# Moving inverses, reads of maxima and a projection by quarters in a decoder kernel on one core

### What is the reference?

```python
x = _layernorm(x + _L0_attn_ref(x, ...))          # gated linear attention, a scan over the tokens
x = _layernorm(x + _L0_xattn_ref(x, ctx_1024, ...))
x = _layernorm(x + _L0_ffn_ref(x, ...))           # sigmoid(xr Wr) * (relu(xk Wk)^2 Wv)
...
scores = jnp.einsum('bqhd,bkhd->bhqk', Q, K) / jnp.sqrt(jnp.float32(HEAD_DIM))
attn = jax.nn.softmax(scores, axis=-1)
out = jnp.einsum('bhqk,bkhd->bqhd', attn, V).reshape(B, Sd, E)
return out @ W_o + b_o
```

### What does the change do?

- The inverse of the first three groups of every batch but the last moves from (slot, 2) to (next slot, 1), and the multiplication behind it from (slot, 3) to (next slot, 3). The fourth group of each batch and all of the last batch keep their places.
- ScalarE reads three of the four rows of maxima a quarter later: (3, 1), (6, 0) and (11, 0) in place of (3, 0), (5, 3) and (10, 3); in stage 1 the second of them stays at (5, 3). The transposes on TensorE stay where they were.
- The row of the third group goes to bank 1 in place of bank 0 in the stages from 2 on.
- The first half of the dense projection moves from (2, 2) to (2, 3).
- Bank 1 is no longer a spare for tiles of maxima in quarters 57 to 60 of stages 0 and 1.
- In the queue of DMAs the third group's gathering of heads moves behind the loads of keys and queries of the next batch.

```diff
--- before.py
+++ after.py
@@ -50,7 +50,7 @@
 
 SIDE_USES = {
     (0, 0): ("V0", "b", 2), (0, 1): ("V1", "b", 1), (1, 2): ("K0", "o", 2), (1, 3): ("K1", "o", 1),
-    (2, 0): ("var", "o", 0), (2, 2): ("y0", "f", 2), (3, 0): ("y1", "f", 1), (3, 2): ("gv0", "r", 0),
+    (2, 0): ("var", "o", 0), (2, 3): ("y0", "f", 2), (3, 0): ("y1", "f", 1), (3, 2): ("gv0", "r", 0),
     (4, 0): ("gy0", "o", 2), (4, 1): ("gy1", "o", 1), (4, 2): ("gv1", "r", 0),
     (5, 0): ("gg", "r", 2), (5, 1): ("gq", "r", 0), (5, 2): ("gk", "r", 1), (5, 3): ("t0", "f", 2),
     (6, 0): ("t1", "f", 0), (6, 1): ("gt0", "o", 1), (6, 2): ("gt1", "o", 2),
@@ -112,6 +112,29 @@
 
 TAIL = [("ty0", 0), ("ty1", 2), ("ty2", 3), ("ty3", 4), ("tt0", 1), ("tt1", 5), ("tr0", 6), ("tf0", 0),
         ("tr1", 2), ("tf1", 3), ("tw0", 4), ("tw1", 1)]
+
+SOON = ((0, 2), (0, 3))
+LATE = ((1, 1), (1, 3))
+
+
+def row_reads(s):
+
+    return {(3, 1): ("b", 1), (5, 3) if s == 1 else (6, 0): ("b", 2), (11, 0): ("b", 3), (15, 0): ("o", 0)}
+
+
+def group_ends(s):
+
+    inverted, normalised = {}, {}
+    b, f = stages(s)[2], stages(s)[3]
+    ends = [(1, f, NG - 1, SOON)] if f is not None else []
+    if b is not None:
+        ends += [(4 * g + 5, b, g, SOON if b == LAST else LATE) for g in range(NG - 1)]
+    for n, batch, g, (inverse, product) in ends:
+        inverted[n + inverse[0], inverse[1]] = (batch, g)
+        normalised[n + product[0], product[1]] = (batch, g)
+    return inverted, normalised
+
+
 FIRST_SUMS = {(14, 2): 0, (14, 3): 1, (15, 0): 2, (15, 2): 3}
 
 
@@ -122,13 +145,18 @@
         spare += [1, 2]
     if s == 0 and 36 <= quarter <= 38:
         spare += [0, 1]
-    if s == 0 and quarter >= 46 or s == 1 and quarter >= 54:
+    if s == 0 and (46 <= quarter <= 56 or quarter > 60) or s == 1 and (54 <= quarter <= 56 or quarter > 60):
         spare.append(1)
     if s == 2 and 13 <= quarter <= 20 or s == 3 and (quarter <= 10 or 13 <= quarter <= 20):
         spare.append(0)
     if s == 2 and quarter >= 28 or s == 3 and (13 <= quarter <= 21 or 26 <= quarter):
         spare.append(2)
     return [3, 4] + spare
+
+
+def row_bank(s, g):
+
+    return (1, 0, 1 if s >= 2 else 0)[g]
 
 
 def score_banks(s, quarter):
@@ -181,7 +209,7 @@
                     use(f"m{h}.{tile}", stage[which], oldest(max_banks(s, NT * n + i)))
                 if (n, i) in ROWS:
                     which, g = ROWS[n, i]
-                    use(f"mr{g}", stage[which], oldest(max_banks(s, NT * n + i)) if g == 3 else (1, 0, 0)[g])
+                    use(f"mr{g}", stage[which], oldest(max_banks(s, NT * n + i)) if g == 3 else row_bank(s, g))
                 if n % 4 == 1 and i == 0:
                     use(f"pv{n // 4}", stage["b"], 7)
     for name, bank in TAIL:
@@ -599,11 +627,13 @@
                     sp.wait_ge(*full_of("gz1", r))
                     sp.dma_start(xT[:, :, :], t["xT"][r + 1]).then_inc(xT_in, 16)
                 if b is not None and b < LAST:
-                    for g in range(3):
+                    for g in range(2):
                         heads_together(b, g)
                 if o is not None:
                     keys_in(o, 2)
                     queries_in(o, 2)
+                if b is not None and b < LAST:
+                    heads_together(b, 2)
             for h in range(2):
                 sp.wait_ge(x3_done, count(NT, LAST, 2 * h + 2))
                 sp.dma_start(out_v[LAST][:, 2 * h:2 * h + 2, :], y3[:, 2 * h:2 * h + 2, :]).then_inc(o_out, 16)
@@ -750,7 +780,7 @@
 
             def feed_forward(f, at):
 
-                if at == (2, 2):
+                if at == (2, 3):
                     for g in range(NG):
                         pe.wait_ge(dense[g], count(64, f, 64))
                     by_token("y0", f, OD, xwd, 0)
@@ -1394,6 +1424,8 @@
             for s in STEPS:
                 r, o, b, f, e = stages(s)
                 stage = {"r": r, "o": o, "b": b, "f": f, "e": e}
+                inverted, _ = group_ends(s)
+                reads = row_reads(s)
                 for n in range(H):
                     group = ((f, NG - 1) if n == 1 else (b, n // 4 - 1)) if n % 4 == 1 else (None, None)
                     for i in range(NT):
@@ -1409,10 +1441,10 @@
                             exp_tile(b, n, i)
                         if s == 0 and (n, i) == (0, 3):
                             first_sigmoid(1)
-                        if (n, i) in ROWS and stage[ROWS[n, i][0]] is not None:
-                            max_rows(stage[ROWS[n, i][0]], ROWS[n, i][1])
-                        if i == 2 and group[0] is not None:
-                            invert(*group)
+                        if (n, i) in reads and stage[reads[n, i][0]] is not None:
+                            max_rows(stage[reads[n, i][0]], reads[n, i][1])
+                        if (n, i) in inverted:
+                            invert(*inverted[n, i])
                         if n == 0 and i == 3 and b:
                             values_set(b)
             tail()
@@ -1816,6 +1848,7 @@
             for s in STEPS:
                 r, o, b, f, e = stages(s)
                 stage = {"r": r, "o": o, "b": b, "f": f, "e": e}
+                _, normalised = group_ends(s)
                 for n in range(H):
                     group = ((f, NG - 1) if n == 1 else (b, n // 4 - 1)) if n % 4 == 1 else (None, None)
                     for i in range(NT):
@@ -1832,8 +1865,8 @@
                                 max_tile(stage[which], h, tile)
                         if group[0] is not None and i == 1:
                             spread(*group)
-                        if group[0] is not None and i == 3:
-                            normalise(*group)
+                        if (n, i) in normalised:
+                            normalise(*normalised[n, i])
             tail()
 
 
```

### What did one profiled run look like?

How to read it: one execution, slowest core, us unless ns; L and a number is a source line. 1 busy time by engine, 2 the same in 40 slices (tenths; PEclk the granted TensorE clock), 3 DMA queues, 4 the chain that set the end, 5 groups by cost and what they waited for, 6 DMA issues and landing times.

```text
span 529.4 us, 6244 instructions
## 1 busy us (share of the span) xinstructions
PE 451.5 (85%) x1923; PEld 189.4 (36%) x1923; DVE 383.4 (72%) x642; ACT 292.3 (55%) x516; POOL 214.0 (40%) x213
## 2 busy tenths in 40 slices
PE   8998789889798858899888889888979878897984
PEld 3432434224232113353342323443423423233553
DVE  4988988674778985377997896797548579733285
ACT  3245351543656744645777656546876345688434
POOL 5569793820368970421679772422000011000000
PEclk9999999989989999999999989998989889899998
DMA  7666571521795223124944042220330510000011
GB/s 213 229 176 163 136 192 50 121 61 30 202 216 130 62 70 99 32 70 112 235 111 112 0 102 69 82 60 2 91 81 10 120 51 2 2 0 1 2 40 40
DMA packets 26511, 47.31 MB, mean 89 GB/s; under 512 B 5456, under 2 KB 16368, under 8 KB 26480
## 3 DMA queue, kind: packets, MB, share of 16 engines
q1 hardware_dynamic: 24512, 44.05, 31.7%
q10 hardware_dynamic: 1968, 2.88, 2.2%
HBM read 35.19 MB, written 9.96 MB: 85 GB/s over the span
## 4 chain that ended last, share of the span: by engine, by line
PE 27%; DVE 15%; ACT 10%; issue 4%; DMA 3%; SPq 1%; ACTq 0%; DVEq 0%
PE bank L635 9%; DVE MX L1583 6%; PE bank L696 5%; PE bank L621 4%; ACT PT L1193 4%; PE bank L682 3%; PE bank L673 3%; DMA QS<-mrow 2%; DVE W L1500 1%; DMA x1T<-OT 1%; ACT den L1205 1%; SPq L458 1%; PE bank L912 1%; DVE den L1589 1%; DVE st L1466 1%
## 5 line engine op out<-in xcount | busy, mean ns | idle before, releaser
L1583 DVE TENSOR_REDUCE MX<-bank 128x1 f32<-128x512 f32 x256 | 166.2, 681 | 98.2 <-PE bank L673 94.1
L1193 ACT ACTIVATE PT<-bank 128x512 f32<-128x512 f32 x256 | 146.3, 597 | 113.8 <-PE bank L682 104.0
L682 PE MATMUL bank<-QS,KS 99*128 99x512 bf16 x256 | 97.5, 394 | 17.1 <-ACT PT L1193 12.0
L673 PE MATMUL bank<-KS,QS 96*128 96x512 bf16 x240 | 91.5, 396 | 19.8 <-DVE MX L1583 18.5
L696 PE MATMUL bank<-PT,Vs 128*32 128x512 f32 x512 | 75.1, 661 | 7.7 <-ACT PT L1193 6.0
L1884 POOL TENSOR_TENSOR W<-qT,W 128x512 f32<-128x512 f32 x48 | 62.7, 1309 | 31.5 <-DVE W L1500 20.3
L682 PEld LDWEIGHTS bank<-QS,KS 99*128 99x128 bf16 x256 | 24.1, 99 | 110.8 <-issue 59.4
L1915 POOL TENSOR_TENSOR MP<-MX,zero 128x16 bf16<-128x16 f32 x15 | 3.9, 263 | 110.7 <-DVE MX L1583 77.2
L673 PEld LDWEIGHTS bank<-KS,QS 96*128 96x128 bf16 x240 | 23.8, 100 | 66.2 <-DVE MX L1583 39.9
L1870 POOL TENSOR_TENSOR W<-kT,W 128x512 f32<-128x512 f32 x32 | 43.8, 1372 | 6.7 <-ACT kT L1044 6.7
L1500 DVE TENSOR_TENSOR_SCAN W<-bank,W 128x512 f32<-128x512 f32 x32 | 38.7, 1210 | 0.2 <-ACT bank L1059 0.2
(11 more groups left out here) (218 smaller groups left out, 708.8 us busy)
## 6 DMA issues: line engine op xcount, KB each, us to landing
W<-v_rows SPq DMA_DIRECT2D x20, 512.0 KB, 10.2
k_parts<-parts SPq DMA_DIRECT2D x24, 128.0 KB, 2.4
KS<-k_parts SPq DMA_DIRECT2D x16, 192.0 KB, 3.6
q_parts<-parts SPq DMA_DIRECT2D x24, 128.0 KB, 2.4
QS<-q_parts SPq DMA_DIRECT2D x16, 192.0 KB, 3.6
cT<-in_cT SPq DMA_DIRECT2D x4, 512.0 KB, 3.5
xtok<-in_x SPq DMA_DIRECT2D x4, 512.0 KB, 10.4
W<-v_rows ACTq DMA_DIRECT2D x4, 512.0 KB, 5.9
```

What stands on the lines that cost most here:

```text
L673: pe.matmul(bank(n, b)[:, :], QS[0:NS, h, i * P:(i + 1) * P], KS[0:NS, h, :], start=True, stop=True).then_inc(filled(n, b), 1)
L682: pe.matmul(bank(name, b)[:, :], KS[0:NR, h, kt * P:(kt + 1) * P], QS[0:NR, h, :], start=True, stop=True).then_inc(filled(name, b), 1)
L1193: act.activation(PT[:, n % 2, j, :], bank(name, b)[:, :], ACT.Exp).then_inc(emptied(name, b), 1)
L1583: dve.tensor_reduce(MX[:, NT * h + i:NT * h + i + 1], bank(n, b)[:, :], AX.X, ALU.max).then_inc(emptied(n, b), 1)
```

### What were the times without the change?

| | before |
|---|---|
| median of 3 runs | 532.19 us |
| the profiled execution's own time | 532.64 us |
| its span in the trace | 529.4 us |
| TensorE busy (matmul) | 451.5 us, 85% |
| VectorE busy | 383.4 us, 72% |
| ScalarE busy | 292.3 us, 55% |
| GpSimd busy | 214.0 us, 40% |
| mean granted TensorE clock | 0.957 of full speed |

### Faster or slower?

The kernel now needs 1.2% less time.

The kernel after takes 525.42 us, the median of 20 runs from 519.97 to 527.26, against 532.28 us of 20 runs of the kernel before. The ratio is 0.9884, with a 95% interval from 0.9858 to 0.9909: 6.9 us less, faster, and within 2%. The profiled execution has a span of 519.5 us (529.4 before) and a granted TensorE clock of 0.963 (0.957 before); with 522.92 us it is the fifth fastest of its 20 runs, of which twelve had a granted clock of 0.951 to 0.954, so its readings of the clock are those of a quicker run than most.

What follows compares the result with a forecast made beforehand. Past its prologue the kernel was taken as bound by TensorE, with only its idle time to win. Gains of 4.3 + 2.8 + 4.0 = 11.1 us, of which 6 were kept, gave 526 us, range 518 to 533.

Steps and rivals of the forecast that it cites:

- a row of maxima in another bank: Feed-forward transposes (line 643) wait 6.4 us in three places; the row moves in two, so two thirds, 4.3 us, gained.
- the later dense projection: Projection waits 3.3 us in three places for gathered heads; a quarter (1.5 us) later, all but about 0.5 goes: 2.8 us.
- the later inverses and reads: On ScalarE, late inverses and reads remove waits; a third of TensorE's 12.0 us wait for exponentials at line 682, 4 us.
- the 5 us that were taken off the sum: Only 6 of the 11 us were kept, as VectorE takes some back and row DMAs' landing, 4.4 us, may grow.
- VectorE takes some of the gain back: VectorE, next in line with 18.5 us of waits at line 673, will take back some of the 11.1 us; no separate size.
- The way to end slower: Later reads before line 682's first scores cost 1.5 us at three groups in four batches: 18 against 7 saved, 543 us; slower 0.03.

### Why was the prediction right?

The prediction said 526 us, by three gains that add up to 11.1 us (a row of maxima in another bank 4.3, the later dense projection 2.8, the later inverses and reads 4.0), of which 6 were kept. The kernel takes 525.42 us. The size of the whole is right, but in part by luck: the 5 us that were taken off the sum were a judgement and not worked out, two of the three terms brought less than was booked, and a fourth gain that the prediction left out made up for them.

**The main cause is the two changes of PSUM banks**, the eight parts of the memory that TensorE writes its results to, each of which it has to wait for until its last use is emptied. These changes alone (the third row of maxima in another bank, and no tiles of maxima in bank 1 while a row is to go there) took the kernel to 526.21 us, ratio 0.987 with an interval from 0.981 to 0.9929, where the whole change has 0.9884. How these 7 us divide is shown in part only. Stretches are measured here from one unload of a group's weighted sums on ScalarE to the next. In the traces the two changes shorten the end of stage 0 from 28.5 us to 26.4, where the transposes of a row had waited 2.61 us for bank 1, and a stretch of stage 3 from 20.65 us to 19.4, 3.3 us that can be pointed at. The later dense projection shortens the starts of two stages by 1.9 us in sum at the same granted clock. Everything but the late inverses measured 524.13 us against 533.34 us, 7.1 us by its ratio of 0.9866; one to two microseconds of that have no place in the traces.

**The row's bank: right in the wait, too large in the gain.** The prediction took two thirds of 6.4 us of waits for a row of maxima, 4.3 us, as gained. Those waits did fall, to 0.7 us; the two stages in which the row moves had held 3.57 and 2.09 us of them. But most of that came back as waits for exponentials, which rose from 12.0 to 16.1 us with the two changes of banks alone. The 3.57 us in stage 2 were the end of another delay: ScalarE stood 2.10 us before an inverse whose shuffle was late, with the exponentials and the read behind it. With the bank changed and the inverse left where it was, the transposes ran at once and a score then waited 2.06 us for those exponentials. In stage 3 three scores waited 2.15 us for exponentials in place of the 2.09 us. What then was left hung on TensorE's clock. Here is the busy time from group 0's unload to group 1's, stage 2 above and stage 3 below, first of before and then with both banks changed; the columns are the stretch and its length, the busy times of TensorE, its weight loads, VectorE, ScalarE and GpSimd, the granted clock, and the DMA's share and rate:

```profile
352.72:379.04 26.32, 21.88 (x103) 10.09 (x103) 20.93 (x37) 16.60 (x31) 4.45 (x7) 0.94 0.09 24
446.18:466.83 20.65, 17.76 (x88) 7.51 (x89) 14.90 (x25) 12.76 (x26) 0.88 (x4) 0.92 0.01 2
```

```profile
349.01:375.34 26.33, 23.13 (x103) 10.72 (x103) 20.74 (x37) 16.82 (x32) 4.46 (x7) 0.87 0.09 24
441.28:460.71 19.43, 16.69 (x88) 7.32 (x89) 14.72 (x25) 12.76 (x25) 0.88 (x4) 1.00 0.01 2
```

In stage 2 TensorE's idle time fell by 1.2 us (from 4.44 to 3.20), and the same 103 matmuls took 1.25 us longer at the lower clock, so nothing was left of the 3.57 us. In stage 3 its idle time fell by only 0.15 us, and the 88 matmuls took 1.07 us less at the higher clock. In the kernel before the clock there was 1.00 up to the wait of 2.09 us and 0.59 in the 2.85 us behind it; in all five traces with the row in its new bank the clock of this stretch is 1.00. So the term is 1.2 us and not 4.3, and nearly all of it is the clock's. The step that failed was to book a wait as a gain by the name of its releaser, without asking what held up the releaser and what else stood behind it. That ScalarE works off its instructions strictly in order is also what the Trainium skill says (PSUM — Partial Sum Buffer, in the section Engine vs sequencer instructions). The trace agrees: the next exponential begins at 358.79 us, as the second half of the inverse that waited (358.25 us, 0.63 long) comes to its end.

**The dense projection: right in size.** The prediction had 2.8 us for it, as waits for the gathered heads. Between two kernels that differ in the later projection alone (all but the late inverses, with it and without it) these waits fell from 5.2 to 2.4 us, by just that; their times, 524.13 and 528.84 us, have intervals that overlap. At a granted clock of 1.00 the start of stage 1 fell from 31.6 us in three kernels with the old place to 30.7 in the two with the new one, and the start of stage 3 from 22.9 us to 21.9, 1.9 us together; the start of stage 2 fell from between 27.8 and 28.4 us to between 27.3 and 27.4. From before to after the start of stage 1 fell by more, 33.58 to 30.77 us, and the rest of that is TensorE's clock. At the start of stage 1 the granted clock was 0.91 in the kernel before; in the kernel after it was 1.00, which is 2.4 GHz throughout. Here is the busy time by stretch, columns as above, first of before and then of after, the start of stage 1 above and the end of stage 2 below:

```profile
210.22:230.15 19.93, 16.97 (x64) 8.05 (x64) 9.36 (x16) 12.31 (x22) 6.32 (x7) 0.91 0.08 21
409.00:423.00 14.00, 11.99 (x53) 5.70 (x51) 7.54 (x13) 5.07 (x11) 0.00 (x0) 0.88 0.51 117
```

```profile
207.69:225.51 17.82, 15.87 (x69) 7.48 (x72) 11.44 (x18) 12.68 (x22) 8.03 (x7) 1.00 0.15 38
403.00:414.00 11.00, 10.47 (x52) 4.71 (x50) 7.82 (x14) 4.83 (x11) 0.00 (x0) 1.00 0.39 85
```

The projection's own first half, eight matmuls, before and after (start us, length us, what; in brackets the idle time before it and what ended it):

```profile
223.24 3.04 PE L635 MATMUL bank<-xwd,x1T 128*128 128x256 f32 x8 [1.92 <-DMA x1T<-OT]
```

```profile
220.14 1.97 PE L665 MATMUL bank<-xwd,x1T 128*128 128x256 f32 x8 [0.91 <-DMA x1T<-OT]
```

After 1.92 us of idleness the eight matmuls took 3.04 us, part of them at the lower level of 1.2 GHz (the granted clock was 0.50 from 224.00 to 227.00); after 0.91 us they took 1.97. The Trainium skill (TensorE: Matmul & The Clock Gate, on HAM oscillation) tells of kernels in which a wait for a DMA brings the lower clock. Both stretches of the kernel before agree with it, with waits of 1.92 and 1.97 us, but not every such wait here does: with the two changes of banks alone a wait of 2.47 us for the heads at the start of stage 3 left the clock at 1.00.

**The late inverses: right in place, but given back.** The prediction counted 4 us for late inverses and reads together. The later reads are worth nothing that shows: 528.84 us with them and both banks, 526.21 us with the banks alone. The late inverses do shorten stage 2: one stretch by 2.5 us on average, at clocks from 0.87 to 1.00, and its end by 2.3 us where the granted clock was 1.00 with and without them. In the kernel before a score waited 1.97 us at that end for a row's DMA, and the clock of the stretch was 0.88. TensorE there, before and after:

```profile
413.82 0.39 PE L682 MATMUL bank<-QS,KS 99*128 99x512 bf16 x1 [1.97 <-DMA QS<-mrow]
414.05 2.57 PE L635 MATMUL bank<-xwv,cT 128*128 128x256 f32 x8
```

```profile
405.81 0.39 PE L712 MATMUL bank<-QS,KS 99*128 99x512 bf16 x1
406.66 2.00 PE L665 MATMUL bank<-xwv,cT 128*128 128x256 f32 x8 [0.47 <-DVE MX L1615]
```

Alone they make the kernel 0.8% faster (529.04 us against 533.34). On top of the rest they are not seen: 524.13 us without them and 525.42 with them, by ratios of 0.9866 and 0.9884. With them TensorE waits 24.3 us for VectorE's maxima and without them 16.8 us, and where they stand alone the transposes of a row at the end of stage 0 wait 3.71 us in place of 2.61. That was the part of the forecast by which VectorE takes some of the gain back. The clock may have a part in it, which is not shown: the six runs without the late inverses had a granted clock of 0.963 to 0.967, and twelve of the 20 with them 0.951 to 0.954. Whether a microsecond or two of the inverses is left stays open, since the intervals of the two kernels overlap.

**What was left out.** The prediction gave the spare bank no term, though the transposes of rows waited 3.5 us in two places for it. It is worth 0.6% by itself (528.45 us against 533.34, ratio from 0.99 to 0.9979), and 2.9 us in its stretch at the end of stage 0 (29.2 us on average without it, 26.3 with it).

**The way to end slower did not come about.** The reads a quarter later were to make the first scores of groups wait 1.5 us more. The waits of scores for row DMAs fell from 4.4 to 1.8 us. With the old inverses they were 4.4 us (the kernel before) and 4.9 us (both changes of banks) without the later reads, and 4.7 to 5.6 us in the three kernels with them: at most about 1 us in place of 18.

### What carries over to other kernels?

A wait is worth what it costs only if its releaser was free to come sooner: before booking it, follow the releaser back on its own engine, and look for something in front of it that waits too, and for other work behind it that will wait in turn. Where tiles of a stream share a bank with a single use that others wait for, try to take the bank out of the stream some quarters ahead; here the waits of the stream rose from 18.5 to 19.2 us and the 3.5 us of the single use went. When many small parts are changed at once, compare the same stretch in several traces: a part of 1 to 3 us separates the kernels there, while medians that spread by 1% do not tell it. Compare the granted clock of the stretch with it: here it hid 1.2 us of a gain in one stretch and made nearly all of another.

### What was not expected of the hardware?

The clock of TensorE goes with much of the spread between executions. Of 29 runs of the kernel before, the four with a mean granted clock of 0.970 to 0.972 took 526.9 to 528.2 us, and the three with 0.941 to 0.944 took 534.2 to 539.8. The same stretch at the start of stage 1, with the same 64 matmuls, took 19.93 us in the kernel before, at a granted clock of 0.91 and with a wait of 1.92 us in it, and 17.97 us with both changes of banks alone, at 1.00 and with a wait of 1.25 us. So a wait that is 0.7 us shorter came with 2 us less. At the end of stage 2 the granted clock was 0.88 before and 1.00 after, and the eight matmuls behind the wait took 2.57 us before and 2.00 us after. Not every such wait brings the lower clock: with everything but the late inverses a score waited 2.21 us at the end of stage 2, and the granted clock of that stretch stayed at 1.00. And a short wait can come before it: with both banks and the later reads, eight matmuls of the projection at the start of stage 2 took 3.65 us behind a wait of 0.47 us, at a granted clock of 0.54, where the kernel before took 1.97 us behind a wait of 0.45 us.
